# The order of scores and weights on TensorE in a cross-attention: pairs of units in place of single ones

## The edit

The loop over the units takes two at a time. TensorE issues the scores of u and u + 1, then the weights of u - 3 and u - 2. Each unit's work, its waits, the buffers and the other engines' programs stay as they are. The small work behind units 4 and 10 now follows the pairs that begin with 4 and 10.

```diff
-                    for u in range(UNITS + LAG):
-                        if u < UNITS:
-                            scores(u)
-                        if u >= LAG:
-                            weighted(u - LAG)
+                    for u in range(0, UNITS + LAG + 1, 2):
+                        for v in (u, u + 1):
+                            if v < UNITS:
+                                scores(v)
+                        for v in (u, u + 1):
+                            if LAG <= v < UNITS + LAG:
+                                weighted(v - LAG)
                         if u == 4:
                             pe.wait_ge(kc_copied, b + 1)
                             for kt in range(KT):
```

## The program it belongs to

```python
q, k, v = proj(hs, Wq, bq, S), proj(at, Wk, bk, T), proj(at, Wv, bv, T)   # [B, 16, 256 or 1601, 16]
scores = jnp.einsum('bhsd,bhtd->bhst', q, k) / scale
scores = jnp.clip(scores, -50.0, 50.0)
scores = jnp.where(attend, scores, -10000.0)
scores = jnp.clip(scores, -50.0, 50.0)
probs = jax.nn.softmax(scores, axis=-1)
ctx = jnp.einsum('bhst,bhtd->bhsd', probs, v)
delta = ctx @ Wo.T + bo            # then scaled, normalised and added to x
...
x = x + tanh(g_xattn[0]) * L0_xattn(layernorm(x), ctx_2048, mask, ...)
x = x + tanh(g_ffn[0])   * L0_ffn(layernorm(x), ...)      # 32 experts
x = x + tanh(g_xattn[1]) * L1_xattn(layernorm(x), ctx_2048, ...)
x = x + tanh(g_ffn[1])   * L1_ffn(layernorm(x), ...)
```

## Where the time went without the edit

| what | value |
|---|---|
| median of 3 runs | 1825.66 us |
| the profiled execution: its time, its span | 1827.8 us, 1826.1 us |
| TensorE matmuls, busy | 1501.0 us (82%) |
| VectorE, busy | 1115.9 us (61%) |
| ScalarE, busy | 853.2 us (47%) |
| 375 to 400 us, a stretch of attention: TensorE, ScalarE, VectorE busy of 25 us; granted clock | 25.00, 22.95, 20.26 us; 1.00 |
| 200 to 225 us, with the start of an attention in it: TensorE busy of 25 us; granted clock | 12.97 us; 0.66 |

### Its profile

The page is one execution under the profiler, slowest core; times in us unless marked ns, Lnnn a source line. Parts: engine busy times, 40 slices in busy tenths (PEclk is TensorE's granted clock), DMA queues, the critical chain, the costliest instruction groups (busy, mean ns, idle before and its releaser), DMA issues. The chain is left out here.

```text
span 1826.1 us, 29387 instructions
## 1 busy us (share of the span) xinstructions
PE 1501.0 (82%) x10116; PEld 1052.2 (58%) x10116; DVE 1115.9 (61%) x1944; ACT 853.2 (47%) x1177; POOL 522.1 (29%) x547
## 2 busy tenths in 40 slices
PE   6798798799799789788987946999989999665663
PEld 5546447447348347346455425888878888544442
DVE  8467477377377377475584654444445554488886
ACT  2284383382472572662752823333323333246655
POOL 4303204105006006005014011545535554312211
PEclk8899899899899899899998976999999999877775
DMA  4951942933915905807708524654344343000000
GB/s 108 156 105 33 138 92 45 140 79 66 136 62 81 164 18 97 165 2 113 148 3 148 88 61 121 149 121 113 93 96 99 86 117 95 38 6 6 11 11 12
DMA packets 125338, 156.13 MB, mean 85 GB/s; under 512 B 47029, under 2 KB 97694, under 8 KB 125246
## 3 DMA queue, kind: packets, MB, share of 16 engines
q1 hardware_dynamic: 123662, 150.14, 42.0%
q0 software_dynamic: 1584, 4.59, 1.0%
HBM read 126.76 MB, written 27.54 MB: 84 GB/s over the span
## 5 line engine op out<-in xcount | busy, mean ns | idle before, releaser
L594 ACT ACTIVATE probs<-ps 128x1024 f32<-128x1024 f32 (+1 forms) x416 | 423.3, 1024 | 183.7 <-PE ps L514 154.4
L751 DVE TENSOR_SCALAR probs<-probs 128x1024 f32<-128x1024 f32 (+1 forms) x416 | 287.3, 691 | 264.2 <-ACT probs L594 264.2
L514 PE MATMUL ps<-qstk,kstk 97*128 97x256 bf16 (+1 forms) x1664 | 269.5, 289 | 91.7 <-DMA qstk<-qparts 89.6
L514 PEld LDWEIGHTS ps<-qstk,kstk 97*128 97x128 bf16 (+1 forms) x1664 | 138.7, 102 | 270.6 <-issue 234.5
L527 PE MATMUL ps<-probs,vaug 128*32 128x256 f32 (+1 forms) x3328 | 274.1, 399 | 10.4 <-issue 7.2
L1225 DVE TENSOR_TENSOR hu<-sg,wb 128x512 f32<-128x512 f32 x96 | 98.3, 1024 | 206.1 <-ACT sg L1103 196.9
L806 POOL TENSOR_SCALAR mv_x<-mv_x 128x2 f32<-128x2 f32 x8 | 1.8, 223 | 696.7 <-DVE mv_x L679 696.7
L1270 POOL TENSOR_TENSOR h_lo<-hw,h_hi 128x512 fp32r<-128x512 f32 x96 | 125.4, 1306 | 223.8 <-ACT h_hi L1105 223.8
L569 ACT ACTIVATE ek<-ps 128x256 f32<-128x256 f32 (+1 forms) x104 | 39.8, 383 | 263.2 <-PE ps L409 263.2
L1105 ACT CAST h_hi<-hw 128x512 fp32r<-128x512 f32 x96 | 59.6, 621 | 199.0 <-DVE hw L1229 199.0
L527 PEld LDWEIGHTS ps<-probs,vaug 128*32 128x32 f32 (+1 forms) x3328 | 68.8, 109 | 106.5 <-issue 80.7
(11 more groups left out here) (266 smaller groups left out, 3126.9 us busy)
## 6 DMA issues: line engine op xcount, KB each, us to landing
kstk<-kparts SPq DMA_DIRECT2D x96, 400.2 KB, 13.8
kparts<-kpart SPq DMA_DIRECT2D x48, 400.2 KB, 4.8
ctx<-ctx SPq DMA_DIRECT2D x9, 1536.0 KB
wb<-wT_rows SPq DMA_DIRECT2D x34, 384.0 KB, 5.4
wb<-wT_rows SPq DMA_DIRECT2D x34, 256.0 KB, 4.8
raw_g<-L_ffn_w_gate SPq DMA_DIRECT2D x34, 192.0 KB, 5.8
raw_u<-L_ffn_w_up SPq DMA_DIRECT2D x34, 192.0 KB, 6.2
raw_d<-L_ffn_w_down SPq DMA_DIRECT2D x17, 384.0 KB, 6.7
```

Of the source, the lines that this page charges most:

```text
L514: mm = pe.matmul(ps[0:n, c:c + S], kstk[0:SROWS, h, t * P:t * P + n], qstk[0:SROWS, h, :], start=True, stop=True)
L594: act.activation(probs[0:n, u % PROBS, :], ps[0:n, c:c + 2 * BANK], ACT.Exp).then_inc(exp_done, 1)
L751: dve.tensor_scalar(probs[0:n, u % PROBS, :], probs[0:n, u % PROBS, :], PROB_MIN, PROB_MAX, ALU.max, ALU.min).then_inc(clip_done, 1)
```

## Timing with the edit

Change in run time: +2.3%.

The kernel by pairs takes 1867.63 us, the median of four runs, against 1824.91 us, slower by 42.7 us. One run of each kernel took far longer (2819.19 us after, 2576.5 us before) and is left out of the ratio, which is 1.0229, with a 95% interval of 1.0203 to 1.0256. The profiled execution took 1868.71 us; its span is 1867.1 us, 41.0 us more than that of before.

A forecast was written before the change was run, and what follows sets the result against it. It took a closed loop of two units, forced by the buffers, to bound the steady attention: 2.31 us against 2.22, +0.09 us for 26 pairs in 8 batches, +19 us, giving 1845 us (8 in 10 between 1825 and 1866).

The forecast's parts named there:

- closed loop of two units: Steady attention by pairs: exponential, scores to weights, weights and three hand-overs; 2.31 us against 2.22, +19 us in all.
- hand-overs: Between engines in the loop: two cost 0.12 us by the clip-to-copy row, three about 0.16 to 0.18.
- everything outside the loop at no cost: Rest of the kernel outside the attention's steady pairs: claimed untouched, with no time added.
- What set the pace before: Steady attention: TensorE, not ScalarE, at 1.112 us per unit; pairs cut its work for two units from 2.22 to about 1.97.
- Why the saving is lost: Steady attention: scores of u+1 wait for exponential u-1; weights of u-3 behind them free the buffer exponential u+1 writes.
- The size of the loop: Per pair: 1.02, 0.54, 0.64 and three hand-overs, 2.28 to 2.37 us; taken as 2.31, +0.09 us.
- upper sum of 2.37: Loop of two units with three hand-overs at full cost, 2.37 us at most; 2.28 where they overlap modelled ends.
- looked like 0.035 us: Hand-over from scores to exponential, 0.035 us, taken to suggest that hand-overs overlap the modelled ends, giving 2.28.
- all 208 pairs: Attention: 26 pairs in each of 8 batches, each charged +0.09 us, +19 us.
- The clock: Attention: new idle time could lower the granted clock from 1.00 and cost over 2%; slower by over 2%: 0.15.
- The other side: Steady loop: weights release the buffer before their modelled end, loop 2.0 us, about 1780 us; faster by over 2%: 0.06.

## Review

### Why the prediction was wrong

It forecast 1845 us (1825 to 1866), slower by 19 us. The kernel became slower by 42.7 us (1867.63 against 1824.91). The main cause is the one it gave, a closed loop of two units that four buffers of probabilities force on the order by pairs (a unit is one tile of scores for four heads): one turn takes 2.385 us, where the order before took 2.226 us for two units. Two steps failed. The loop's hand-overs between engines were sized too small, and the part of the prediction that put everything outside the loop at no cost missed a longer stop of TensorE, some 16 us.

- **What set the pace before.** It said that TensorE did, with 2.22 us for two units, and that pairs would cut TensorE's own work to about 1.97 us by halving the changes between scores and weights. The direction holds: with pairs and six buffers of probabilities two units took 2.096 us and the kernel 1812.7 us, a little faster than before (ratio 0.9932, 0.9902 to 0.9963). The 1.97 us themselves were not reached in any run. Six buffers without pairs changed nothing (1825.0 us), so it is the pairs that save this time, once the buffers let them.
- **Why the saving is lost.** It said that the second unit's scores wait for the exponential whose PSUM buffer they overwrite, that the weights now stand behind these scores, and that the exponential after them waits for the weights, since they hold its buffer of probabilities. The trace shows that wait: ScalarE idles 0.45 us in each pair until weights end, 104.2 us in all, with 175 waits, where it never waited for weights before. With two more buffers the wait is gone and the kernel is 55 us faster (1867.63 to 1812.7), of which 39.1 us lie in the steady part of the attention, where only the loop acts. This is the main cause.
- **The size of the loop: mis-sized.** The terms were exponential 1.02, scores to weights 0.54, weights 0.64 and three hand-overs, 2.28 to 2.37 us, of which it took 2.31, so 0.11 us for the hand-overs. The loop measures 2.385 us: 1.02, 0.06 from the exponential to the scores, 0.54, and 0.77 from the start of the weights to the next exponential. It has two hand-overs, and they cost 0.19 us, 0.06 behind the exponential and 0.13 behind the weights. The row that told better was the one from the last clip of an attention to the copy of its sums, 0.76 us with weights between; it gave the upper sum of 2.37, and the prediction leaned to the lower because another hand-over, from scores to exponential, looked like 0.035 us. The loss per pair is thus 0.16 us and not 0.09. It also counted all 208 pairs; the first units of a batch lose nothing (85.9 against 85.6 us for the first eight steps in 8 batches). In two runs TensorE waited ahead of each batch's attention until its keys and the next batch's context had landed, so that few transfers ran beside it and the stop was gone; there the pairs took 2089.54 us and the order one by one 2063.41 us, one run each, so the loop costs 26.1 us in all, and not 19.
- **The stop at unit 16: not seen.** In every batch TensorE stops once in the middle of its work with nothing to wait for that the profile shows, 0.79 us before and 2.77 us after in the first batch, while the second half of the keys is being moved and the DMA engines are full. The prediction had no term for it: it held that the rest of the kernel is untouched. The steps between the 8th and 20th exponentials of the batches cost 21.6 us more than before; in the two runs with few transfers beside the attention the difference between the orders there is 119.4 - 114.0 = 5.4 us, the loop's share, so the stop and the lower clock behind it cost about 16 us. The stop is TensorE waiting for a block of its own instructions: it lies at the same instruction each time, all 30 stops in the traces end 1.4 to 2.0 us after that block has landed, whether they last 0.27 or 3.54 us, and with few transfers beside the attention there is none in either order. The block starts to move 20.5 us behind a batch's first exponential in the order by pairs and 18.3 us in the order before, and TensorE reaches the instruction at which it stops at about the same time (21.5 and 21.0 us). Why the block is later in the pairs wasn't tried and is open.
- **The clock.** The risk that the new small idle times would lower the granted clock did not come true: with 0.23 us of idle TensorE in each pair it stayed 1.00. The longer stops were followed by a lower one, in seven of the eight batches: in the first it was 0.63 over the 4.6 us behind the stop (1.00 in the same window before), and sixteen matmuls of weights took 1.94 us and not 1.07.
- **The other side.** It allowed for weights that free the buffer ahead of their modelled end, a loop of 2.0 us and 1780 us. The exponential that waits for them starts 0.13 us behind that end, not ahead of it.

### What to carry to other kernels

A reordering that saves an engine time can lengthen the loop in which buffers come free: write down, for each buffer, which instruction frees it and what now stands ahead of that instruction, and add up one turn. Here a turn of two units took 2.385 us against 2.226 us in the order before, and two more buffers of 4 KB per partition turned a loss of 2.3% into a gain of 0.7%. Take hand-overs from a row that has the whole step in it, from one engine's end to another's start, and not from modelled ends of matmuls.

### What the runs showed of the hardware that was not expected

TensorE's own instructions come over the DMA engines in blocks beside the data: the page of before counts 78 packets and 1.28 MB in the instruction queue, 16.4 KB each, and every one of 30 stops of TensorE, 0.27 to 3.54 us long, ended 1.4 to 2.0 us after such a block had landed. In the 17.3 us behind a batch's first exponential no such block moved while the keys filled the DMA engines (91.8%), and one did in the run with few transfers (7.5%). The Trainium skill, "Runtime: NRT & Kernel Launch", section "Instruction fetch mechanics", says that an engine's instructions are refilled in 16 KiB blocks through a DMA queue that its sequencer drives itself, and that the cost of crossing a boundary is "mostly hidden". The size agrees with the 16.4 KB; the cost was hidden in all eight batches of either order where few transfers ran beside the attention, and beside full DMA engines a step between two exponentials grew to as much as 4.9 us.

ScalarE starts exponentials closer together than one of them lasts: 1.94 us for two of 1.02 us, so 0.92 us apart, where nothing holds it up. Its busy time of 1.02 us is not the least time per unit.
